# New instruction orders for the four compute engines of a GAT and mixture-of-experts layer

## The edit

The other three lists in full, TensorE's own lines left out:

```diff
     "ACT": """
-        W_a.0 node_scores.0 mix.0 node_scores.1 gnn_rows.0 softmax.0 split_W1_hi.0 split_W1_hi.1 split_W1_hi.2
-        probT.0 mix.1 split_W1_hi.3 affine.0 softmax.1 probT.1 ffn_norm.0 turn_rows.0 up.0.0 up.0.1 up.0.2
-        gatesT.0 affine.1 up.0.3 up.0.4 up.0.5 up.0.6 ffn_norm.1 up.0.7 softmax.2 probT.2 up.1.0 mix.2 up.1.1
-        up.1.2 up.1.3 gatesT.1 up.1.4 up.1.5 affine.2 up.1.6 softmax.3 probT.3 up.1.7 ffn_norm.2 mix.3 up.2.0
-        up.2.1 up.2.2 up.2.3 gatesT.2 affine.3 up.2.4 up.2.5 up.2.6 up.2.7 ffn_norm.3 softmax.4 probT.4 mix.4
-        up.3.0 up.3.1 up.3.2 gatesT.3 affine.4 up.3.3 up.3.4 up.3.5 ffn_norm.4 up.3.6 up.3.7 up.4.0 up.4.1
-        gatesT.4 up.4.2 up.4.3 up.4.4 up.4.5 up.4.6 up.4.7
+        W_a.0 split_W1_hi.0 node_scores.0 split_W1_hi.1 mix.0 node_scores.1 split_W1_hi.2 split_W1_hi.3
+        softmax.0 probT.0 gnn_rows.0 softmax.1 affine.0 probT.1 turn_rows.0 mix.1 ffn_norm.0 up.0.0 up.0.1
+        up.0.2 up.0.3 gatesT.0 affine.1 up.0.4 up.0.5 up.0.6 up.0.7 ffn_norm.1 softmax.2 up.1.0 probT.2 up.1.1
+        mix.2 gatesT.1 up.1.2 up.1.3 up.1.4 affine.2 up.1.5 softmax.3 probT.3 up.1.6 mix.3 ffn_norm.2 up.1.7
+        up.2.0 up.2.1 up.2.2 up.2.3 gatesT.2 affine.3 softmax.4 up.2.4 up.2.5 probT.4 mix.4 ffn_norm.3 up.2.6
+        up.2.7 up.3.0 gatesT.3 up.3.1 affine.4 up.3.2 up.3.3 up.3.4 ffn_norm.4 up.3.5 up.3.6 up.3.7 up.4.0
+        up.4.1 gatesT.4 up.4.2 up.4.3 up.4.4 up.4.5 up.4.6 up.4.7
     """,
     "DVE": """
-        norm_stats.0 normalise.0 norm_stats.1 normalise.1 mask.0 mask.1 scores.0 probT.0 scores.1 project.0
-        affine.0 mask.2 ffn_stats.0 split_W1_lo.0 split_W1_lo.1 ffn_norm.0 norm_stats.2 norm_stats.3 probT.1
-        project.1 logits.0 normalise.2 gates.0 affine.1 bias_term.0 node_scores.2 ffn_stats.1 down.0.0
-        down.0.1 ffn_norm.1 down.0.2 scores.2 down.0.3 logits.1 down.0.4 probT.2 normalise.3 down.0.5 gates.1
-        norm_stats.4 down.0.6 mask.3 mask.4 node_scores.3 down.0.7 project.2 bias_term.1 affine.2 down.1.0
-        down.1.1 scores.3 down.1.2 ffn_stats.2 down.1.3 down.1.4 ffn_norm.2 down.1.5 normalise.4 down.1.6
-        logits.2 probT.3 down.1.7 gates.2 project.3 affine.3 node_scores.4 bias_term.2 ffn_stats.3 down.2.0
-        down.2.1 ffn_norm.3 scores.4 down.2.2 down.2.3 down.2.4 down.2.5 logits.3 gates.3 down.2.6 down.2.7
-        probT.4 project.4 affine.4 ffn_stats.4 bias_term.3 ffn_norm.4 down.3.0 down.3.1 down.3.2 logits.4
-        gates.4 down.3.3 down.3.4 down.3.5 down.3.6 down.3.7 bias_term.4 down.4.0 down.4.1 down.4.2 down.4.3
-        down.4.4 down.4.5 down.4.6 down.4.7
+        norm_stats.0 normalise.0 norm_stats.1 split_W1_lo.0 normalise.1 mask.0 mask.1 scores.0 scores.1
+        probT.0 project.0 affine.0 split_W1_lo.1 ffn_stats.0 probT.1 norm_stats.2 ffn_norm.0 project.1
+        norm_stats.3 logits.0 gates.0 affine.1 normalise.2 bias_term.0 down.0.0 down.0.1 ffn_stats.1 down.0.2
+        down.0.3 node_scores.2 ffn_norm.1 mask.2 scores.2 down.0.4 normalise.3 mask.3 down.0.5 down.0.6
+        norm_stats.4 logits.1 gates.1 probT.2 down.0.7 node_scores.3 project.2 bias_term.1 affine.2 down.1.0
+        down.1.1 scores.3 down.1.2 down.1.3 ffn_stats.2 down.1.4 ffn_norm.2 probT.3 normalise.4 mask.4
+        down.1.5 project.3 logits.2 gates.2 affine.3 node_scores.4 down.1.6 down.1.7 scores.4 probT.4
+        bias_term.2 ffn_stats.3 down.2.0 down.2.1 down.2.2 ffn_norm.3 down.2.3 down.2.4 project.4 logits.3
+        down.2.5 down.2.6 gates.3 affine.4 ffn_stats.4 ffn_norm.4 down.2.7 bias_term.3 down.3.0 down.3.1
+        down.3.2 down.3.3 logits.4 gates.4 down.3.4 down.3.5 down.3.6 down.3.7 bias_term.4 down.4.0 down.4.1
+        down.4.2 down.4.3 down.4.4 down.4.5 down.4.6 down.4.7
     """,
     "POOL": """
-        norm_stats.0 norm_stats.1 project.0 split_W1_lo.2 ffn_stats.0 split_b2.0 ffn_norm.0 norm_stats.2
-        project.1 logits.0 split_W1_lo.3 normalise.2 affine.1 ffn_stats.1 norm_stats.3 ffn_norm.1 logits.1
-        normalise.3 project.2 norm_stats.4 affine.2 ffn_stats.2 ffn_norm.2 logits.2 project.3 normalise.4
-        affine.3 ffn_stats.3 ffn_norm.3 logits.3 project.4 affine.4 ffn_stats.4 ffn_norm.4 logits.4
+        norm_stats.0 norm_stats.1 split_W1_lo.2 split_W1_lo.3 project.0 ffn_stats.0 split_b2.0 ffn_norm.0
+        project.1 logits.0 norm_stats.2 norm_stats.3 affine.1 normalise.2 ffn_stats.1 ffn_norm.1 normalise.3
+        logits.1 project.2 affine.2 ffn_stats.2 norm_stats.4 normalise.4 ffn_norm.2 project.3 logits.2
+        affine.3 ffn_stats.3 logits.3 ffn_norm.3 project.4 affine.4 ffn_stats.4 logits.4 ffn_norm.4
     """,
 }
```

More of the change, by code:

```diff
@@ L47 @@
         warm.0 warm.0 warm.0 warm.0 warm.0 warm.0 warm.0 warm.0 warm.0 warm.0 warm.0 warm.0 warm.0 warm.0
[L48 to L61, removed]
@@ L62 @@
-        bias_term.4 up.4.2 up.4.3 up.4.4 down.4.1 down.4.2 up.4.5 down.4.3 down.4.4 up.4.6 up.4.7 down.4.5
-        down.4.6 down.4.7
+        warm.0 warm.0 W_a.0 warm.0 warm.0 node_scores.0 warm.0 warm.0 warm.0 warm.0 warm.0 warm.0 warm.0
+        warm.0 scores.0 mix.0 warm.0 warm.0 warm.0 node_scores.1 warm.0 warm.0 warm.0 warm.0 warm.0 warm.0
+        warm.0 mix.1 scores.1 probT.0 warm.0 gnn_rows.0 warm.0 project.0 warm.0 warm.0 warm.0 warm.0 warm.0
+        warm.0 warm.0 warm.0 warm.0 warm.0 warm.0 warm.0 warm.0 warm.0 probT.1 warm.0 warm.0 warm.0 warm.0
@@ new lines @@
+        warm.0 warm.0 warm.0 warm.0 warm.0 warm.0 warm.0 warm.0 warm.0 warm.0 turn_rows.0 warm.0 warm.0 warm.0
+        warm.0 warm.0 warm.0 warm.0 warm.0 warm.0 warm.0 warm.0 warm.0 project.1 warm.0 warm.0 warm.0 warm.0
+        ffn_norm.0 warm.0 warm.0 warm.0 warm.0 warm.0 warm.0 warm.0 warm.0 warm.0 warm.0 warm.0 logits.0
+        warm.0 warm.0 warm.0 warm.0 up.0.0 up.0.1 up.0.2 up.0.3 gatesT.0 down.0.0 bias_term.0 down.0.1 up.0.4
+        down.0.2 down.0.3 up.0.5 up.0.6 up.0.7 scores.2 ffn_norm.1 down.0.4 down.0.5 logits.1 up.1.0 down.0.6
@@ new lines @@
+        probT.2 down.0.7 up.1.1 mix.2 up.1.2 project.2 down.1.0 gatesT.1 down.1.1 bias_term.1 up.1.3 up.1.4
+        up.1.5 scores.3 down.1.2 down.1.3 up.1.6 down.1.4 probT.3 down.1.5 mix.3 up.1.7 ffn_norm.2 project.3
+        down.1.6 logits.2 up.2.0 down.1.7 up.2.1 up.2.2 up.2.3 gatesT.2 scores.4 down.2.0 bias_term.2 down.2.1
+        up.2.4 up.2.5 probT.4 down.2.2 down.2.3 down.2.4 ffn_norm.3 mix.4 up.2.6 project.4 logits.3 up.2.7
+        down.2.5 down.2.6 down.2.7 up.3.0 gatesT.3 up.3.1 down.3.0 up.3.2 up.3.3 up.3.4 bias_term.3 up.3.5
@@ L64 @@
+        ffn_norm.4 down.3.1 down.3.2 down.3.3 down.3.4 logits.4 up.3.6 up.3.7 down.3.5 up.4.0 down.3.6
+        down.3.7 gatesT.4 up.4.1 up.4.2 up.4.3 bias_term.4 down.4.0 down.4.1 down.4.2 up.4.4 up.4.5 up.4.6
+        up.4.7 down.4.3 down.4.4 down.4.5 down.4.6 down.4.7
     """,
     "ACT": """
-        W_a.0 node_scores.0 mix.0 node_scores.1 gnn_rows.0 softmax.0 split_W1_hi.0 split_W1_hi.1 split_W1_hi.2
-        probT.0 mix.1 split_W1_hi.3 affine.0 softmax.1 probT.1 ffn_norm.0 turn_rows.0 up.0.0 up.0.1 up.0.2
```

## What the kernel has to compute

```python
def gnn(h, adj, W, a, gamma, beta):            # graph attention, one graph
    Wh = h @ W
    e = (Wh @ a1)[:, None] + (Wh @ a2)[None, :]
    e = where(e > 0, e, 0.2 * e)
    e = where(adj > 0, e, -9e15)
    h_prime = softmax(e, axis=1) @ Wh
    return gelu(layernorm(h_prime) * gamma + beta)

def ffn(x, gamma, beta, Wr, br, W1, b1, W2, b2):   # 8 experts, the top 2 are weighted
    xn = layernorm(x) * gamma + beta
    logits = xn @ Wr + br
    w = softmax of the two largest logits, 0 for the other experts
    y = sum over e of w[:, e] * (gelu(xn @ W1[e] + b1[e]) @ W2[e] + b2[e])

x = x + gnn(layernorm(x), adj, ...)
x = x + ffn(x, ...)
```

## The kernel as it stood

| | before |
|---|---|
| time, median of 3 runs | 158.95 us |
| time of the profiled execution | 158.8 us |
| its span, slowest core (core 0) | 156.7 us |
| spans of the other cores | 154.1 to 156.0 us |
| mean granted TensorE clock, core 0; other cores | 0.956; 0.956 to 0.978 |
| TensorE (PE) busy | 142.1 us, 91% |
| VectorE (DVE) busy | 109.1 us, 70% |
| ScalarE (ACT) busy | 82.8 us, 53% |
| GpSimd (POOL) busy | 44.9 us, 29% |
| first expert product (`up.0.0`) starts | 28.56 us |

### One profiled run, no edit

One profiled execution on the slowest core, in us unless ns is written; L12 is line 12 of the kernel. 1 busy time (PEld: TensorE's weight loads), 2 busy tenths in 40 slices (PEclk: granted clock), 3 DMA queues, 4 the chain that ended last, 5 costly groups with the idle time before them and its releaser, 6 DMA issues.

```text
span 156.7 us, 3093 instructions; the slowest of 8 cores (154.1 to 156.7 us)
## 1 busy us (share of the span) xinstructions
PE 142.1 (91%) x1010; PEld 133.6 (85%) x1010; DVE 109.1 (70%) x458; ACT 82.8 (53%) x163; POOL 44.9 (29%) x79
## 2 busy tenths in 40 slices
PE   5999537956999997999999999999999999999992
PEld 5889427946999997999988789999888999999991
DVE  0463769997689999999499894669747485534433
ACT  3139375524588951879384442947837632263330
POOL 5220537972532605320507420320340210000000
PEclk9999985796599999999999999999999999999999
DMA  3878950000000001000010000000200000020001
GB/s 92 168 213 235 243 162 2 0 2 0 2 4 0 0 2 38 0 0 0 4 52 0 0 0 4 0 2 0 73 0 0 0 0 4 0 67 0 4 0 50
DMA packets 8919, 5.58 MB, mean 36 GB/s; under 512 B 948, under 2 KB 8392, under 8 KB 8904
## 3 DMA queue, kind: packets, MB, share of 16 engines
q1 hardware_dynamic: 8752, 5.33, 12.7%
q10 hardware_dynamic: 152, 0.07, 0.2%
HBM read 4.34 MB, written 1.05 MB: 34 GB/s over the span
## 4 chain that ended last, share of the span: by engine, by line
PE 49%; DVE 6%; POOL 2%; issue 2%; DVEq 0%; POOLq 0%
PE y_bank L778 27%; PE hid_bank L810 6%; PE hid_bank L816 6%; PE hid_bank L811 6%; DVE acc L562 2%; PE bank_a L920 1%; POOL x_Wa L396 1%; PE bank_c L898 1%; PE bank_b L820 1%; POOL x L414 1%; PE bank_a L820 1%; DVE st_h L543 1%; DVE st_f L543 1%; PE bank_b L908 0%; DVE top_at L705 0%
## 5 line engine op out<-in xcount | busy, mean ns | idle before, releaser
L458 ACT ACTIVATE hid<-hid_bank,b_sb 128x384 f32<-128x384 f32 (+2 forms) x80 | 45.4, 601 | 40.7 <-PE hid_bank L816 29.7
L778 PE MATMUL y_bank<-W_sb,hid 128*128 128x128 f32 x504 | 61.3, 276 | 0.2 <-DVE acc L562 0.2
L778 PEld LDWEIGHTS y_bank<-W_sb,hid 128*128 128x128 f32 x504 | 59.5, 193 | 1.1 <-issue 0.3
L562 DVE SCALAR_TENSOR_TENSOR acc<-y_bank,gate,acc 128x128 f32<-128x128 f32 x126 | 36.1, 343 | 20.2 <-PE y_bank L778 19.8
L810 PE MATMUL hid_bank<-xn_hi,W_lo 128*128 128x384 f32 (+2 forms) x80 | 31.0, 388 | 0.2
L811 PE MATMUL hid_bank<-xn_hi,W_hi 128*128 128x384 f32 (+2 forms) x80 | 29.1, 364 | 0.0
L816 PE MATMUL hid_bank<-xn_lo,W_hi 128*128 128x384 f32 (+2 forms) x80 | 28.2, 363 | 0.0
L810 PEld LDWEIGHTS hid_bank<-xn_hi,W_lo 128*128 128x128 f32 x80 | 16.5, 206 | 1.8 <-ACT hid L458 0.8
L811 PEld LDWEIGHTS hid_bank<-xn_hi,W_hi 128*128 128x128 f32 x80 | 16.5, 206 | 1.1
L816 PEld LDWEIGHTS hid_bank<-xn_lo,W_hi 128*128 128x128 f32 x80 | 16.1, 202 | 1.4
L827 PE MATMUL hid_bank<-ident 128*128 128x128 f32 x75 | 13.0, 329 | 1.6 <-POOL ident L336 1.6
(11 more groups left out here) (128 smaller groups left out, 179.6 us busy)
## 6 DMA issues: line engine op xcount, KB each, us to landing
W_sb<-L_ffn_W_dram SPq DMA_DIRECT2D x4, 256.0 KB, 7.1
x_in<-x_dram SPq DMA_DIRECT2D x2, 256.0 KB, 8.1
adj_in<-adj_dram SPq DMA_DIRECT2D x2, 256.0 KB, 6.7
out_dram<-acc SPq DMA_DIRECT2D x2, 256.0 KB, 2.3
x_in<-x_dram SPq DMA_DIRECT2D x2, 192.0 KB, 5.3
adj_in<-adj_dram SPq DMA_DIRECT2D x2, 192.0 KB, 5.5
out_dram<-acc SPq DMA_DIRECT2D x2, 192.0 KB, 2.1
x_in<-x_dram SPq DMA_DIRECT2D x1, 128.0 KB, 2.9
```

The lines of the kernel that those rows point to most:

```text
L458: a.activation(hid[e % NH][:, h, 0:tokens], hid_bank[m % NHB][:, 0:tokens], ACT.Gelu, bias=b1_sb[:, m:m + 1]).then_inc(act[m], 1)
L562: ins = v.scalar_tensor_tensor(acc[q][:, j, :], y[:, j * D:(j + 1) * D], gate[q][:, j, e:e + 1], acc[q][:, j, :], ALU.mult, ALU.add)
L778: ins = t.matmul(y[:, j * D:(j + 1) * D], hid[e % NH][:, h, cols], W2_sb[:, e * HH + h, :], start=(h == 0), stop=(h == HH - 1))
```

## A guess before measuring

TensorE was taken as the limit, by late inputs and slow clock up to 46 us. Gains of 3.5 us (prologue) and 6 us (gates, clock), less 2 us for VectorE, gave 7.5 us: 151.5 us, range 147 to 157.

## Timing with the edit

Change in run time: -4.7%.

The kernel after takes 151.68 us (median of 4 runs, 150.15 to 151.98), the kernel before 158.95 us; the ratio is 0.953, 95% interval 0.942 to 0.964.

The account below looks back on a forecast made before the run.

Parts of the forecast that it names:

- Where TensorE is the limit: Whole kernel: TensorE waits for late inputs up to 46 us, then runs slow; afterwards busy almost without a gap.
- The total: Whole kernel: 9.5 us of gains less 2 us given back leaves 7.5 us, a time of 151.5 us.
- The prologue, 3.5 us earlier: Ahead of the first expert product: new lists clear delays and fill gaps, so that product starts 3.5 us earlier.
- The parts that were named: Prologue: h_affine takes 1.60 us, a mask waits 1.26 us, TensorE idles 4.36 us before probT.1, and the clock dips.
- Late gates and slow clock, 2.57 + 3.5 = 6 us: At gates.0: TensorE's 2.57 us wait for gate_parts and 3.5 us of slow clock both go, 6 us.
- VectorE gives back 2 us: VectorE, at 90% or more from 47 to 74 us, has its work asked for sooner; 2 us taken off.
- The way to no gain: W1 copies hold ScalarE, VectorE's backlog makes TensorE wait in block 1, its clock falls again: about 158 us.
- its first step: In the prologue, the W1 copies hold ScalarE until their loads land; no separate size given.

## Looking back

### Why the prediction was right in its sum and wrong in its terms

**The main cause.** The kernel got 4.7% faster since VectorE's and GpSimd's lists now fit each other in the first 45 us of the expert products: GpSimd delivers the small results that VectorE stands for first, and runs its long instructions where VectorE's aren't stretched by them. With GpSimd's old list put back alone, the kernel took 159.04 us, the same as before (ratio 1.000, 0.996 to 1.004), and the part from the first expert product to the end went from 121.65 to 128.30 us. Late gates of block 0 put back, with GpSimd's products `x_Wa` of block 2 again ahead of block 1's residual sum, cost 5.3 us of that part. The two losses overlap; they can't be added. Early gates alone in the kernel before gave nothing in time (ratio 1.005), and with the first expert sums and GpSimd's residual sum moved as well 1.3% (2.4 us of the part behind the first product). Whether GpSimd's list alone would help the old kernel wasn't tried, and the last 3.5 us between that run and the kernel after aren't split up: TensorE's longest waits there are for `s`, `y_norm` and `h_gain`, all of them VectorE's. The 45 identity transposes ahead of the first expert product are worth about 1 us.

**Where TensorE is the limit: half right.** The prediction said that TensorE waits for late inputs up to 46 us and is busy almost without a gap later. The place is right: behind the first expert product, all the gain came within 45 us. But it took TensorE as the engine whose losses add up, and there it is VectorE that is behind. In the kernel before, TensorE's waits behind that product are for VectorE's `gate_parts` (2.3 to 3.9 us) and `h_gain` (0.8), and only 0.4 us for ScalarE's `gateT`; on core 1 VectorE is busy 42.4 of the first 45 us behind the product, TensorE 40.2. Over the whole kernel VectorE's busy time fell from 109.1 to 102.7 us with the same 458 instructions, and on one core went from 102.6 back to 106.4 us with GpSimd's old list, together with the whole gain (in these 45 us it then also stood waiting for GpSimd: busy 39.3 us, against 42.0 in the kernel after). Where VectorE is stretched matters as well as how much: with ScalarE's W1 copies moved behind the first softmax it was busy 104.2 us on that core, all ahead of the first product, and the part behind it took 121.7 us as before.

**The total: right, by luck.** 7.5 us were forecast from 159 us, and 7.2 us of the span came (156.7 to 149.5); 151.5 us against 151.68. On the slowest core 0.7 us came in the prologue and 6.5 behind it. The sum had 3.5 and 6 there, and took off 2 us that weren't lost: the prologue's excess and the 2 us nearly cancel.

**The prologue, 3.5 us earlier: mis-sized, by waits that aren't on its path.** The first expert product starts 0.7 us earlier on the slowest core, and 1.4 us on average. The parts that were named did happen (`h_affine` 1.60 to 0.62 us, no idle 4.36 us, full clock). But the 4.36 us were a wait for block 1's `prob`, and the first expert product needs block 0. Behind that wait, on the same core of the kernel before, TensorE stood still once more, for block 0's `y_norm` (the weight load of this step waits for it on each of the eight cores, 0.2 to 1.4 us):

```profile
24.59 0.69 PE L820 MATMUL bank_a<-ident,y_norm 128*128 128x128 f32 x2 [0.98 <-DVE y_norm L568]
```

In the means of the eight cores, block 1's softmax starts 4.1 us earlier (21.14 to 17.00 us), but block 0's own 2.2 us later (11.94 to 14.15), and block 0's residual sum `x`, from which `y_norm` is made, at 20.30 us in place of 20.17. The 1.4 us came only behind `x`. What was put into the estimate too small is what now stands ahead of block 0 on ScalarE. The first W1 copy waits 2.71 us for its load, so that block 0's `x_normT` comes at 10.23 us in place of 7.90, and block 1's softmax now stands ahead of block 0's GELU. Putting the copies behind the first softmax brought block 0's softmax to 11.45 us, and still left the start of the first product at 26.04 us against 26.12: the GpSimd split that follows the copies then stretched block 1's `neg_max` from 0.15 to 1.23 us on every core, block 1's softmax started at 16.82 us against 17.00, and block 0's GELU stands behind it.

**Late gates and slow clock, 2.57 + 3.5 = 6 us: the size right, the split wrong.** 5.9 us came on average behind the first product, 6.5 on the slowest core. But the prediction took the granted clock's shortfall as time. With the wait filled with identity transposes, the cores that kept the full clock won 0.9 to 1.2 us for 1.7 us of shortfall; with the gates alone moved, a core with 1.7 us of shortfall lost some 1.4 us by it, estimated against cores with none; with 45 transposes taken out of the kernel after, 1.8 to 3.1 us of shortfall made that part 0.7 us longer; with GpSimd's old list, cores with 1.7 us of it and cores with none took the same 128.3 us. A slow TensorE is partly or wholly hidden while it is VectorE that is behind. And it took moving block 0's gates (gates.0) ahead of normalise.2, which makes the inputs of `x_Wa`, as enough. Moving them alone turned the wait of 2.3 to 3.9 us for `gate_parts` into one of 0.0 to 1.0 us and one of 2.0 us for the expert sums. It took 1.6 us off the part behind the first product on the four cores where the clock stayed full, nothing on the others, and left the time as it was.

**VectorE gives back 2 us: wrong.** The prediction read 90% and more as a backlog of work. Part of it was stretched by GpSimd: on core 1, `h_affine` fell from 499 to 347 ns each, `score` from 777 to 585 and `picked` from 284 to 182, while the expert sums, which read PSUM, stayed at 343 and 344. The same lists in groups by line, before and after:

```profile
L562 DVE SCALAR_TENSOR_TENSOR acc<-y_bank,gate,acc 128x128 f32<-128x128 f32 x126 | 36.1, 343 | 19.3 <-PE y_bank L778 18.9
L666 DVE SCALAR_TENSOR_TENSOR h_affine<-h_gain,scale_h,gnn_gain_bias 128x128 f32<-128x128 f32 x16 | 7.1, 499 | 1.0 <-POOL scale_h L362 1.0
```

```profile
L563 DVE SCALAR_TENSOR_TENSOR acc<-y_bank,gate,acc 128x128 f32<-128x128 f32 x126 | 36.1, 344 | 16.2 <-PE y_bank L779 15.8
L667 DVE SCALAR_TENSOR_TENSOR h_affine<-h_gain,scale_h,gnn_gain_bias 128x128 f32<-128x128 f32 x16 | 4.6, 347 | 0.4 <-POOL scale_h L363 0.4
```

The Trainium skill's page "SBUF — State Buffer", section "SBUF: two separate sides", says that VectorE and GpSimd share one pair of SBUF ports as an exclusive lock, which VectorE wants when it reads two SBUF operands or runs in a fast mode, and that the one who comes second waits for the other's whole instruction. The rows agree in the length and in the sums: with GpSimd's old list `top_den`, 2 elements a partition, took 1.24 us beside a GpSimd instruction of 1.27 us, and the sums, with one operand in PSUM, weren't touched. By it a GpSimd instruction costs VectorE up to its own length, however small VectorE's is. `top_den` reads one operand, so by the page it would have to be in the fast mode; no row here shows the mode. The prediction had seen this at `top_w` and not carried it to the whole list.

**The way to no gain: its first step came, the rest didn't.** The copies did hold ScalarE, but VectorE had no backlog that made TensorE wait in block 1 (its longest wait behind the first product is 0.6 us), and the clock stayed full.

### What to carry to other kernels

Where two engines stretch each other and also wait for each other, judge their orders together: GpSimd's list put back alone took away the whole gain of 6 us behind the first product, a part of each list put back took most of it, and the gates moved alone gave nothing in time. Before taking a long wait as a gain, look in the waiting engine's suppliers for what stands next behind the piece that is moved (here VectorE's wait for `x_Wa`, ahead of the first expert sums). Don't price a dip of the clock at its whole shortfall where another engine is behind; here it cost between nothing and about four fifths of it. An idle gap is worth its length only if what follows it is on the path: here TensorE's longest wait, for block 1, wasn't what held block 0's first expert product.

### What the runs showed of the hardware that wasn't expected

The same wait makes the clock fall on some cores and not on others. With GpSimd's old list TensorE waits 2.1 us for `gate_parts` 5.7 us behind the first expert product, on each of the four cores compared; two fall to 0.72 and 0.69 of full speed over the 5 us from 5 us behind that product on, two stay at 1.00. The two at full clock then wait 1.56 us for `s`, the two slow ones don't, and all four take the same time. The Trainium skill's page "TensorE: Matmul & The Clock Gate", section "HAM oscillation — how this bites in real kernels", says that a kernel whose TensorE keeps waiting falls to the slow clock again and again; the kernel before does so twice, and the kernel after, with transposes in the waits of the prologue, not once before its last 3 us. What a fall costs is told above: from nothing to about four fifths of its shortfall in these runs.

From the first expert product on, the kernel after takes 121.57 to 121.71 us on each of the eight cores, while that product starts anywhere between 24.93 and 27.85 us: what differs between its cores is all in the prologue, where the loads come in. A part of the kernel that starts behind the loads can so be compared within 0.2 us in a single profile, while the interval of the times is 1.1% either way.
